# One rounding pass and a clip in place of two sign passes, a running maximum over |h|, and four gate tiles summed per token tile

**Profile.** How to read it: one execution, slowest core, us unless ns; L and a number is a source line. 1 busy time by engine, 2 the same in 40 slices (tenths; PEclk the granted TensorE clock), 3 DMA queues, 4 the chain that set the end, 5 groups by cost and what they waited for, 6 DMA issues and landing times.

```text
span 3181.2 us, 33320 instructions; the slowest of 8 cores (3150.2 to 3181.2 us)
## 1 busy us (share of the span) xinstructions
PE 2964.0 (93%) x13516; PEld 1385.7 (44%) x13516; DVE 1476.3 (46%) x1047; ACT 1356.6 (43%) x995; POOL 73.9 (2%) x20
## 2 busy tenths in 40 slices
PE   7898199997999999999999999998599999999997
PEld 4555144343444444444444444444244444444443
DVE  3444222222355555566777777767622603405201
ACT  2556577676445554554676666665000100100101
POOL 0000000000000000000000000000201020020100
PEclk7878599998999999999999999999699999999998
DMA  6888789998677677677799889985844735627421
GB/s 196 277 284 304 264 283 310 310 306 287 232 244 258 240 254 248 242 264 251 248 268 260 261 244 265 264 243 143 287 149 177 272 125 201 242 106 260 177 80 66
DMA packets 142664, 746.97 MB, mean 235 GB/s; under 512 B 12336, under 2 KB 29040, under 8 KB 61936
## 3 DMA queue, kind: packets, MB, share of 16 engines
q1 hardware_dynamic: 142512, 744.85, 71.7%
HBM read 598.00 MB, written 146.80 MB: 234 GB/s over the span
## 4 chain that ended last, share of the span: by engine, by line
PE 69%; DMA 19%; ACT 5%; issue 4%; DVE 3%; SPq 1%; DVEq 0%; ACTq 0%
PE pA L594 17%; PE pB L594 17%; PE pB L628 14%; PE pA L628 14%; DMA sg_scr<-sg 6%; DMA oq_scr<-oqb 6%; DMA wst<-gw 3%; PE pA L531 2%; PE pA L527 2%; PE pB L504 1%; DMA os<-ow 1%; ACT junk L994 1%; DMA hb<-vw 1%; ACT sgnb L968 1%; ACT wq L964 1%
## 5 line engine op out<-in xcount | busy, mean ns | idle before, releaser
L594 PE MATMUL pA<-X,wq 128*128 128x512 bf16 x4096 | 901.5, 381 | 23.6 <-DVE sg L810 15.8
L594 PE MATMUL pB<-X,wq 128*128 128x512 bf16 x4096 | 899.1, 380 | 6.0 <-DVE sg L810 5.2
L594 PEld LDWEIGHTS pA<-X,wq 128*128 128x128 bf16 x4096 | 402.1, 98 | 513.4 <-issue 37.2
L594 PEld LDWEIGHTS pB<-X,wq 128*128 128x128 bf16 x4096 | 400.9, 98 | 494.1 <-issue 14.2
L628 PE MATMUL pA<-owb,hq 128*128 128x512 fp8e4 x2048 | 448.7, 382 | 27.6 <-DVE hq L869 27.6
L628 PE MATMUL pB<-owb,hq 128*128 128x512 fp8e4 x2048 | 443.3, 379 | 0.0
L1034 ACT ACTIVATE junk<-zb,cols 128x2048 bf16<-128x2048 f32 x16 | 31.9, 1992 | 921.5 <-DVE cols L895 921.5
L964 ACT ACTIVATE wq<-wst,cols 128x2048 bf16<-128x2048 f32 x128 | 255.0, 1992 | 173.0 <-PE pB L594 86.5
L628 PEld LDWEIGHTS pA<-owb,hq 128*128 128x128 bf16 x2048 | 201.6, 98 | 273.5 <-issue 35.3
L628 PEld LDWEIGHTS pB<-owb,hq 128*128 128x128 bf16 x2048 | 200.4, 98 | 241.6
L968 ACT ACTIVATE sgnb<-wst,cols 128x2048 bf16<-128x2048 f32 x128 | 254.4, 1988 | 0.0
(11 more groups left out here) (105 smaller groups left out, 1593.8 us busy)
## 6 DMA issues: line engine op xcount, KB each, us to landing
os<-ow SPq DMA_DIRECT2D x128, 1024.0 KB, 9.0
wst<-gw SPq DMA_DIRECT2D x124, 1024.0 KB, 11.0
wst<-vw SPq DMA_DIRECT2D x64, 1024.0 KB, 6.5
h_scr<-hb SPq DMA_DIRECT2D x64, 1024.0 KB, 9.2
hs<-h_scr SPq DMA_DIRECT2D x64, 1024.0 KB, 7.7
owb<-oq_scr SPq DMA_DIRECT2D x64, 1024.0 KB, 5.3
os<-vw SPq DMA_DIRECT2D x32, 1024.0 KB, 15.3
hb<-vw SPq DMA_DIRECT2D x32, 1024.0 KB, 15.3
```

What stands on the lines that cost most here:

```text
L594: mm = e.matmul(ps[:, n * 512:(n + 1) * 512], wq[j % NWQ][:, k, :], X[:, k, n * 512:(n + 1) * 512], start=(k == 0), stop=(k == NK - 1))
```

**Timings so far.**

- time, median of 3 runs: 3188.95 us (3187.13 to 3228.74)
- the profiled execution: 3182.76 us, span of its slowest core 3181.2 us
- TensorE matmul busy: 2964.0 us (93%)
- VectorE busy: 1476.3 us (46%)
- ScalarE busy: 1356.6 us (43%)
- one sign pass (L964): 1992 ns
- adding two sign tiles (L771): 1216 ns
- evicting one job (L810): 2289 ns
- one maximum over `h` (L828): 2292 ns

**Computes.**

```python
def bit_linear(x, w, b):
    gamma_x = clip(max(abs(x), axis=-1), 1e-05, None)
    scale_x = 127.0 / gamma_x
    x_dq = clip(round(x * scale_x), -128.0, 127.0) / scale_x
    gamma_w = clip(mean(abs(w)), 1e-05, None)
    w_dq = clip(round(w / gamma_w), -1.0, 1.0) * gamma_w
    return einsum('bsd,hd->bsh', x_dq, w_dq) + b

x = u                                      # (4, 4096, 2048), float32
y = butterfly(x @ W_b_rank @ W_b_state) @ W_c_rank @ W_c_model + D_vec * x
x = layernorm(x + y)
gate = silu(bit_linear(x, gate_w, gate_b))   # hidden width 8192
val  = bit_linear(x, val_w, val_b)
x = layernorm(x + bit_linear(gate * val, out_w, out_b))
```

**Patch.** Each weight tile takes one ScalarE pass, in place in its slot: times 1/threshold, written as 32-bit integers. VectorE clips it to -1..1 into `wq` (or into the fp8 tile of the output weights), and the slot is free for the next load when VectorE has read it, no longer when ScalarE has. |h| is made by a ScalarE pass into `habs`, and VectorE keeps one running maximum in place of a maximum and a minimum. All 64 gate tiles are summed inside the 16 token tiles, four in each.

```diff
 F32 = mybir.dt.float32
 BF16 = mybir.dt.bfloat16
 FP8 = mybir.dt.float8e4
+I32 = mybir.dt.int32
 BF = ml_dtypes.bfloat16
 AF = mybir.ActivationFunctionType
 ALU = mybir.AluOpType
...
 NG = 4
 UT = 256
 NU = TOK // UT
-NAB = 3
+NAB = 4
 INV_D = 1.0 / DM
 INV_W = 1.0 / (DM * HID)
 EPS = 1e-5
...
 NHQ = 20
 NZ = 6
 
-(C_EPS, C_TG, C_TGN, C_TV, C_TVN, C_TO, C_TON, C_ISV, C_TOTG, C_TOTV,
+(C_EPS, C_TG, C_TGI, C_TV, C_TVI, C_TO, C_TOI, C_ISV, C_TOTG, C_TOTV,
  C_TOTO, C_ISO) = range(12)
 G_, V_ = 0, 1
 
...
         return ph2.enter_context(nc.sbuf_tensor(name, shape, dt))
 
     wq = [second("wq%d" % i, [128, NK, 128], BF16) for i in range(NWQ)]
-    sgnb = [second("sgnb%d" % i, [128, 2048], BF16) for i in range(2)]
     oqb = [second("oqb%d" % i, [128, 4, 2, 512], FP8) for i in range(2)]
     sg = [second("sg%d" % i, [128, TOK]) for i in range(2)]
     hb = [second("hb%d" % i, [128, TOK]) for i in range(2)]
     hmax = second("hmax", [128, TOK])
-    hmin = second("hmin", [128, TOK])
+    habs = second("habs", [128, TOK])
     os_ = [second("os%d" % i, [128, DM]) for i in range(2)]
     ph2.close()
     p12.close()
...
     v_wq = sem("v_wq")
     v_ev = sem("v_ev")
     v_h = sem("v_h")
-    v_habs = sem("v_habs")
+    v_max = sem("v_max")
     v_toto = sem("v_toto")
     v_tho = sem("v_tho")
     v_oq = sem("v_oq")
...
     a_vabs = sem("a_vabs")
     a_wq = sem("a_wq")
     a_silu = sem("a_silu")
+    a_habs = sem("a_habs")
     a_oa = sem("a_oa")
     a_oq = sem("a_oq")
     a_zs = sem("a_zs")
...
                 load_ut(s // 2 + 2)
             if s >= 1:
                 store_x1(s - 1)
-        for j in range(NT * NAB, NPA):
-            load_pa(j)
-            if j == NT * NAB:
-                store_x1(NT - 1)
+        store_x1(NT - 1)
 
         def load_w(j):
-            e.wait_ge(a_wq, j - NWS + 1)
+            e.wait_ge(v_wq, j - NWS + 1)
             e.dma_start(wst[j % NWS][:, :], w_src(j)
                         ).then_inc(d_w[j % NWS], 16)
 
...
                 if n - 2 < NH:
                     e.wait_ge(a_oa, n - 1)
                 else:
-                    e.wait_ge(a_oq, n - 2 - NH + 1)
+                    e.wait_ge(v_oq, n - 2 - NH + 1)
             e.dma_start(os_[n % 2][:, :], ow_h[n % NH, :, :]
                         ).then_inc(d_os[n % 2], 16)
 
...
                                   start=(k == 0), stop=(k == NK - 1))
             mm.then_inc(p_job, 1)
 
-        e.wait_ge(v_habs, 1)
+        e.wait_ge(v_max, NH)
         for s in range(NT):
             mm = e.transpose(pA[:, s * 128:(s + 1) * 128],
                              hmax[:, s * 128:(s + 1) * 128], idf[:, :])
...
         e.wait_ge(v_bch, 1)
         for s in range(NT):
             mm = e.transpose(pB[:, s * 128:(s + 1) * 128],
-                             sg[0][:, s * 128:(s + 1) * 128], idf[:, :])
+                             obb[:, s * 128:(s + 1) * 128], idf[:, :])
         mm.then_inc(p_shrow, 1)
         e.wait_ge(v_shrow, 1)
 
...
 
             e.tensor_scalar(col(base), total, INV_W, 1e-5, ALU.mult, ALU.max)
             e.drain()
-            e.tensor_single_scalar(col(base + 1), col(base), -0.5, ALU.mult)
-            e.tensor_single_scalar(col(base), col(base), 0.5, ALU.mult)
+            e.reciprocal(col(base + 1), col(base))
             e.drain()
 
         e.wait_ge(a_abs, NPA)
...
             e.wait_ge(p_totv, 1)
             threshold(C_TV, pset[NVA % 2][:, 0:1])
             e.engine_nop().then_inc(v_thv, 1)
-            e.reciprocal(col(C_ISV), col(C_TV))
-            e.drain()
-            e.tensor_single_scalar(vbc[:, :], vbc[:, :], col(C_ISV), ALU.mult)
+            e.tensor_single_scalar(vbc[:, :], vbc[:, :], col(C_TVI), ALU.mult)
 
         e.wait_ge(st_x1[1], 16 * (NT // 2))
         e.wait_ge(st_x1[0], 16 * (NT // 2))
         e.memset(hmax[:, :], 0.0)
-        e.memset(hmin[:, :], 0.0)
-
-        def sum_signs(j):
+
+        def clip_w(j):
             e.wait_ge(a_wq, j + 1)
-            w = wq[j % NWQ][:, :, :].rearrange("p k h -> p (k h)")
-            e.tensor_tensor(w, w, sgnb[j % 2][:, :], ALU.add
-                            ).then_inc(v_wq, 1)
-
-        def sum_oq(c):
+            if j >= NWQ:
+                e.wait_ge(p_job, j - NWQ + 1)
+            e.tensor_scalar(wq[j % NWQ][:, :, :].rearrange("p k h -> p (k h)"),
+                            wst[j % NWS][:, :].bitcast(I32), 1.0, -1.0,
+                            ALU.min, ALU.max).then_inc(v_wq, 1)
+
+        def clip_ow(c):
+            n, b = NH + c, c // 2
             e.wait_ge(a_oq, c + 1)
-            q = oqb[c // 2 % 2][:, :, c % 2, :]
-            e.tensor_tensor(q, q, junk[c % 2][:, :]
-                            .rearrange("p (n d) -> p n d", d=512), ALU.add,
-                            saturate=False).then_inc(v_oq, 1)
+            if c % 2 == 0 and b >= 2:
+                e.wait_ge(st_oq[b % 2], 16 * (b // 2))
+            e.tensor_scalar(oqb[b % 2][:, :, c % 2, :],
+                            os_[n % 2][:, :].bitcast(I32)
+                            .rearrange("p (n d) -> p n d", d=512), 1.0, -1.0,
+                            ALU.min, ALU.max, saturate=False
+                            ).then_inc(v_oq, 1)
 
         def out_w_sums():
             e.wait_ge(a_oa, NH)
...
             threshold(C_TO, pset[OWQ % 2][:, 0:1])
             e.engine_nop().then_inc(v_tho, 1)
 
-        sum_signs(0)
-        sum_signs(1)
+        def take_max(v):
+            e.wait_ge(a_habs, v + 1)
+            e.tensor_tensor(hmax[:, :], hmax[:, :], habs[:, :], ALU.max
+                            ).then_inc(v_max, 1)
+
+        clip_w(0)
+        clip_w(1)
         v = 0
         for j in range(NJ):
             mat, i = JOBS[j]
             if j + 2 < NJ:
-                sum_signs(j + 2)
+                clip_w(j + 2)
+            if j >= 1 and JOBS[j - 1][0] == V_:
+                take_max(v - 1)
             if j == NVA - 1:
                 value_sums()
             if j == OWQ - 1:
...
             if j >= 1:
                 for n in OW_AT[j - 1]:
                     if n >= NH:
-                        sum_oq(n - NH)
+                        clip_ow(n - NH)
             e.wait_ge(p_job, j + 1)
             ps = pset[j % 2]
             if mat == G_:
...
                     e.wait_ge(a_silu, i + 1)
                 e.drain()
                 e.scalar_tensor_tensor(h[:, :], h[:, :], vbc[:, i:i + 1],
-                                       gate[:, :], ALU.add, ALU.mult)
-                e.drain()
-                e.tensor_tensor(hmax[:, :], hmax[:, :], h[:, :], ALU.max)
-                e.tensor_tensor(hmin[:, :], hmin[:, :], h[:, :], ALU.min
-                                ).then_inc(v_h, 1)
+                                       gate[:, :], ALU.add, ALU.mult
+                                       ).then_inc(v_h, 1)
                 v += 1
         for n in OW_AT[NJ - 1]:
-            sum_oq(n - NH)
-        e.drain()
-        e.scalar_tensor_tensor(hmax[:, :], hmin[:, :], -1.0, hmax[:, :],
-                               ALU.mult, ALU.max).then_inc(v_habs, 1)
-
+            clip_ow(n - NH)
+        take_max(NH - 1)
         e.wait_ge(p_mt, 1)
         mh, s2, sh = col(C_MH, NT), col(C_S2, NT), col(C_SH, NT)
         e.tensor_reduce(mh, pA[:, :].rearrange("p (s t) -> p s t", t=128),
...
         e.tensor_single_scalar(sh, sh, col(C_TV), ALU.mult)
         e.tensor_single_scalar(s2, s2, col(C_TO), ALU.mult)
         e.drain()
-        e.tensor_copy(sg[0][:, :].rearrange("p (s t) -> p s t", t=128),
+        e.tensor_copy(obb[:, :].rearrange("p (s t) -> p s t", t=128),
                       cols[:, C_SH:C_SH + NT].unsqueeze(2)
                       .to_broadcast([128, NT, 128])).then_inc(v_bch, 1)
         e.wait_ge(p_shrow, 1)
...
             e.activation(junk[0][:, :], ub[s % 2][:, :], AF.Square,
                          bias=col(C_T + s % 2), accum_out=var)
             rstd(col(C_T + 6 + s % 2), var).then_inc(a_rs, 1)
-        e.wait_ge(a_rs, NT)
-        for j in range(NT * NAB, NPA):
-            sum_gw(j)
 
         e.wait_ge(v_thg, 1)
 
-        def signs(j):
-            th = C_TG if JOBS[j][0] == G_ else C_TV
+        def round_w(j):
+            inv = C_TGI if JOBS[j][0] == G_ else C_TVI
             if JOBS[j] == (V_, NA):
                 e.wait_ge(v_thv, 1)
             e.wait_ge(d_w[j % NWS], slot_count(NPA + j - NWS, NWS))
-            if j >= NWQ:
-                e.wait_ge(p_job, j - NWQ + 1)
-            e.activation(wq[j % NWQ][:, :, :].rearrange("p k h -> p (k h)"),
-                         wst[j % NWS][:, :], AF.Sign, bias=col(th))
-            if j >= 2:
-                e.wait_ge(v_wq, j - 1)
-            e.activation(sgnb[j % 2][:, :], wst[j % NWS][:, :], AF.Sign,
-                         bias=col(th + 1)).then_inc(a_wq, 1)
+            e.activation(wst[j % NWS][:, :].bitcast(I32), wst[j % NWS][:, :],
+                         AF.Identity, scale=col(inv)).then_inc(a_wq, 1)
 
         def sum_ow(n):
```

(25 more changed lines are left out.)

**After the run.** The edit cost 3.5% of the run time.

The changed kernel takes 3305.61 us against 3191.54 us (medians of 10 runs each), a ratio of 1.0353 with a 95% interval of 1.032 to 1.0385: 3.5% slower, some 114 us. In some runs of every kernel the cores of one die had a lower clock; the ratios, and the times given for the last two experiments, leave these runs out.

A forecast was written before the change was run, and what follows sets the result against it. TensorE was taken to bound most of the projection stage; 3189 us, +115 for the gate jobs, -42 for the start, -2.5 for the maximum and +10 for the output weights gave about 3270 us, 8 in 10 between 3210 and 3320.

The forecast's parts named there:

- main step: Gate jobs: eviction, clip, weight load and gate store close in one job, +110 us over 22 jobs, +115 with value sums.
- The length of that chain: Gate jobs: one turn from eviction to the next takes 20.5 us in place of 15.5 us.
- The rival in the prediction: Gate jobs: the store doesn't queue behind loads, lands in 6.8 us; kernel about 3155 us; no chance of its own given.
- The earlier start: Ahead of the gate jobs: TensorE's 42.4 us wait for the threshold goes, the token stage stretches a little: -42 us.
- One maximum less at the end: End of the kernel: one maximum fewer, -2.5 us.
- The step that failed: While output weights are rounded: VectorE takes ScalarE's waits for stores between evictions, +10 us.

The follow-up runs named there:

- the last two experiments: Side tiles for all weights, against the kernel with them for gate and value only: 3148.36 us; the same with maximum and minimum of before: 3142.64 and 3144.66 us.

**Why the prediction was right, with one term mis-sized.**

The forecast was 3270 us, between 3210 and 3320 us, and slower by over 2%; 3305.61 us was measured. Its main step, that a new wait in the gate jobs outweighs all that is gained elsewhere, held. Its sum came to +80.5 us, and +114 us was measured. That the sum came so near owes something to luck: the gate jobs were put 14 us too high and the gain at the start 14 us too high as well, and the two cancel. What is left is nearly all in the stretch in which output weights are rounded, put 39 us too low.

**The main cause.** The gate jobs lost 101 us, and the whole kernel, with what it gained and lost elsewhere, 114 us. A weight slot is released by VectorE's clip, which comes behind the eviction of job j, where ScalarE's pass had released it one job ahead. The sync queue works in program order, so the gate store j-1 behind that load waits as well, and eviction j+1 needs this store. With the store alone moved ahead of the load, the stretch from job 0 to eviction 24 (VectorE's emptying of PSUM after job 24) fell from 478.5 to 372.8 us (before: 377.4), and the kernel from 3305.61 to 3208.35 us; the slots were held as long as in the change. With the order as in the change, but the gate and value tiles rounded into tiles of their own so that ScalarE's pass releases the slot, the stretch took 367.3 us. So the loss needs both: a late release, and in the queue a store behind the load that waits for it.

**The length of that chain.** It was forecast as 20.5 us a job in place of 15.5, built from a 2.3 us eviction, a 1.3 us clip and 4.8 MB at 310 GB/s. The profile has 19.7 us on the slowest core: 3.5 us from the eviction's start to the weight load, some 2 us more to the store's issue, and 14.1 us (median) until the store has landed. The stretch grew by 101 us where +115 was forecast. The Trainium skill, DMA: Bandwidth & Descriptors, section Queues, rings and completion order, says that each DMA engine takes descriptors in the order of its ring; the trace agrees, with 5.9 us (median, 500 to 800 us) for the weight load that is issued first into an empty queue and 14.1 us for the store that is issued last. The rival in the prediction, a store that doesn't queue behind the loads and lands in 6.8 us, did not come: between 500 and 800 us the quickest took 13.0 us. The 6.8 us was also misread: it is the quickest reload of a gate result before, and the quickest gate store before took 8.9 us.

**The earlier start.** Summing four gate tiles per token tile was to give 42 us. With it alone the kernel went to 0.9902 of its time, 31 us; in the changed kernel job 0 starts 28 us earlier. TensorE's wait for the threshold, 42.4 us, is gone in the changed kernel, but the token stage takes longer, with 296 GB/s of transfers where there were 262: its last transposes ended at 343.3 us before and at 358.6 us after (medians of the cores). The direction was right, the allowance for this too small. That the added transfers make the stage longer is the likely reason, and no run took them apart from the added sums on ScalarE.

**One maximum less at the end.** From the start of the last eviction to the transposes of the maximum it took 11.8 us before and 9.3 us after: the 2.5 us that were forecast.

**The step that failed: the stretch in which output weights are rounded (evictions 77 to 127).** It was put at +10 us, for the waits of VectorE for stores, and it cost +49 us. Those waits moved to VectorE as forecast (157.0 us of ScalarE's before, 138.7 us of VectorE's after), but with every other part mended they held nothing: the stretch then took 693.2 us, and 698.2 us before the change. The prediction looked at who waits for the stores and put the later release of the output weights' slots at nothing. These tiles have two slots only, and after the change a slot is released by the clip, which stands in VectorE's order behind the maximum over |h|; the |h| pass stands in ScalarE's order behind the rounding pass, which waits for the load. Where the slots of the gate and value tiles were already released early, the stretch took 756.1 us; with the output weights too rounded into a tile of their own, so that ScalarE's pass releases the slot, it fell to 705.1 us. Taking only the |h| pass out of the changed kernel gave 24 us, and 12 us where all slots were released early: half of its cost comes through this loop, and 12 us stay its own. The Trainium skill, PSUM — Partial Sum Buffer, section Engine vs sequencer instructions, calls the queues of ScalarE and VectorE strict FIFO; the trace agrees, with the |h| pass that starts at 1993.21 us, right behind a rounding pass that had idled 8.19 us for its load.

**The clock's share.** The loop costs more than the waits. On core 5 TensorE stood still for 5.7 us between evictions 77 and 127 before the change and for 41.9 us after it, and the same 3200 matmuls took 711.6 us in place of 693.8, at a granted clock of 0.97 in place of 1.00. So 36 us of the 54 us that this core lost there are pauses, and 18 us are matmuls at a lower clock. With all slots released early the matmuls of this stretch took 693.0 us on this core, at 1.00.

**What the halved work was worth.** ScalarE's busy time fell by 241 us and VectorE's by 214 us, and TensorE was the bound, so none of it shows directly. With all slots released early, through 16-bit side tiles, the same rounding passes, clips and |h| pass take 3148.36 us (middle one of three runs), 0.9862 of the kernel before (0.978 to 0.9945). The gate tiles alone gave 0.9902 (0.9858 to 0.9946). The two can't be told apart, so the new arithmetic neither gained nor cost anything that these runs show on the whole; what was slow is where the slots are released.

**What to carry to other kernels.**

When a pass in place of two writes into its own input slot, ask which engine now releases the slot, what stands ahead of that release in this engine's order, and which transfers stand behind the waiting one in the queue. A store that others wait for belongs ahead of a load that waits for a late release. Count a loop in jobs: a chain of 31.2 us over two jobs cost 15.6 us a job here, and one of 19.7 us that closed in one job cost all of it. And when one slot loop is found, follow every other set of slots that the change treats alike, the one with the fewest slots first: while output weights were rounded it was the two slots of the output weights that cost time, and not the four of the gate and value weights.

**What the runs showed of the hardware.**

A clip of a 128 x 2048 tile costs 1219 ns from 32-bit integers to bf16, and 684 ns from 16-bit integers, while with an fp8 output it stays at 1223 and 1222 ns. The rows of the groups (line, engine, operation, out<-in, count, busy and mean ns, idle before), first of the changed kernel, then of the one with side tiles for all weights:

```profile
L766 DVE TENSOR_SCALAR wq<-wst 128x2048 bf16<-128x2048 int32 x128 | 156.0, 1219 | 1.0 <-ACT wst L960 1.0
...
L775 DVE TENSOR_SCALAR oqb<-os 128x2048 fp8e4<-128x2048 int32 x64 | 77.5, 1223 | 169.4 <-DMA oq_scr<-oqb 138.7
```

```profile
L768 DVE TENSOR_SCALAR wq<-wi 128x2048 bf16<-128x2048 int16 x128 | 87.6, 684 | 2.1 <-ACT wi L964 2.1
...
L777 DVE TENSOR_SCALAR oqb<-junk 128x2048 fp8e4<-128x2048 int16 x64 | 77.5, 1222 | 126.0 <-DMA oq_scr<-oqb 107.5 <-ACT junk L983 18.5
```

The Trainium skill, VectorE: DVE Perf Modes, section The perf-mode tier table, gives 1227 ns for such an operation on fp32 and 693 ns on bf16 tiles of 2048; the clips to bf16 here come within 10 ns of the column of their input's width, while the one from 16-bit integers to fp8 took 1222 ns.

TensorE pays for pauses in the clock as well: in the gate jobs of the changed kernel the granted clock was 0.91, and a job that started after 7.38 us of idling took 16.26 us of matmuls, against 13.98 us for a job without a pause. This was hidden there, since the store was still under way; while the output weights were rounded, it was not.

A sum of waits can mislead: between 1600 and 2150 us ScalarE waited 323.9 us for loads of output weights in the changed kernel, and 311.4 us with all slots released early, where TensorE was busy with matmuls for 18 us more in the same time, 2442 of them in place of 2300. What counts is whether the wait holds back the next load.
